# Reordering the last two steps of a software-pipelined three-layer block

### Which function is being tuned?

```
x = _layernorm(x + windowed_attention(x))           # layer 1: 16 heads of 16
x = _layernorm(x + cross_attention(x, ctx_1024))    # layer 2: 1 head of 256, causal
x = _layernorm(x + _L0_ffn_ref(x))                  # layer 3, below

for e in range(4):                                  # 4 groups of tokens
    xn = _layernorm(x[:, e*n:(e+1)*n], norm_w, norm_b)
    m = d // 2 ** e                                 # group e uses the first m features
    q, k, v = xm @ q_w[:, :m].T + q_b, ...          # xm = xn[..., :m]
attn = softmax(q k^T * d ** -0.5); attn_out = attn v  # 8 heads of 32
out_e = attn_out[:, sl, :m] @ o_w[:m, :m].T + o_b[:m]; padded; + x
```

### What does the change do?

For the steps in which stage A has run out (`draining`), of which only step 17 has C1 as well, VectorE computes XN before `divide3` instead of after it, and TensorE does `Z` before the second half of the output product over PT3, then both projections, then `C4`; ten idle products of that step are gone. In step 18, C2_last is put ahead of the wait for V3_plain, and the four idle products behind that wait are gone.

```diff
+        def draining(t):
+
+            return fixed(t) and t - LAG["A"] >= NB
...
+            def norm_XN(c1):
+
+                dve.wait_ge(proj3, 4 * c1 + 1)
+                for rows, k, t0, t1 in NESTED:
+                    nc.vector.tensor_scalar(XN[0:rows, k, t0:t1], bank_of("Z")[0:rows, k * S + t0:k * S + t1],
+                                            B3[0:rows, 0, k:k + 1], B3[0:rows, 1, k:k + 1],
+                                            ALU.mult, ALU.add).then_inc(xn_ready, 1)
...
+                if on("C1", t) and draining(t):
+                    norm_XN(c1)
                 if on("C", t):
                     divide3(c)
-                if on("C1", t):
-                    dve.wait_ge(proj3, 4 * c1 + 1)
...
+                if on("C1", t) and not draining(t):
+                    norm_XN(c1)
...
                 Pk(3)
+                if on("C", t):
+                    C2_last(t)
                 if last_one:
                     pe.wait_ge(v3_plain, NB)
-                    keep_busy(4, "m1")
-                if on("C", t):
-                    C2_last(t)
                 Pv(0)
...
                 scores(0, 1)
+                if on("C1", t) and draining(t):
+                    Z(t)
                 if on("C", t):
                     C3_products(t, 1)
                 scores(0, 2)
-                if on("C1", t):
+                if on("C1", t) and not draining(t):
                     Z(t)
+                if on("C1", t) and draining(t):
+                    C1_qk(t, "C1q", W3q)
+                    C1_qk(t, "C1k", W3k)
...
-                if last_one or second_last:
+                if last_one:
                     keep_busy(10, "m1")
                 if on("C", t):
                     C4(t)
                 products(1)
                 scores(3, 2)
                 products(2)
-                if on("C1", t):
+                if on("C1", t) and not draining(t):
                     C1_qk(t, "C1q", W3q)
                 products(3)
-                if on("C1", t):
+                if on("C1", t) and not draining(t):
                     C1_qk(t, "C1k", W3k)
```

### Where does the old version spend its time?

The page is one execution under the profiler, slowest core; times in us unless marked ns, Lnnn a source line. Parts: engine busy times, 40 slices in busy tenths (PEclk is TensorE's granted clock), DMA queues, the critical chain, the costliest instruction groups (busy, mean ns, idle before and its releaser), DMA issues.

```text
span 700.3 us, 17943 instructions
## 1 busy us (share of the span) xinstructions
PE 649.8 (93%) x6152; PEld 465.7 (66%) x6152; DVE 495.4 (71%) x1820; ACT 350.8 (50%) x788; POOL 278.8 (40%) x492
## 2 busy tenths in 40 slices
PE   7888899999999999999999999999999999979875
PEld 5456667767767776667776776677777676656543
DVE  4657386878678687778768777868868687866352
ACT  2134546564554646465463646455464646435421
POOL 3133445344235445434344544324444534414310
PEclk9899899999999999999999999999999999999998
DMA  8843325170613325060422516061332506100000
GB/s 273 241 140 109 103 68 160 38 205 32 189 51 96 118 75 165 31 210 30 147 79 75 150 55 186 31 184 56 117 94 79 164 31 193 35 17 16 1 16 16
DMA packets 46893, 71.38 MB, mean 102 GB/s; under 512 B 3760, under 2 KB 39280, under 8 KB 43760
## 3 DMA queue, kind: packets, MB, share of 16 engines
q1 hardware_dynamic: 46832, 70.67, 34.0%
HBM read 41.30 MB, written 29.36 MB: 101 GB/s over the span
## 4 chain that ended last, share of the span: by engine, by line
PE 60%; DVE 19%; issue 9%; ACT 6%; POOL 2%; DVEq 1%; ACTq 0%; POOLq 0%
PE misc L854 7%; PE acc L854 6%; PE acc L1114 4%; PE misc L860 4%; PE row_ps L921 4%; PE col_ps L1086 3%; ACT PT L580 3%; PE misc L1138 3%; PE row_ps L854 3%; PE row_ps L943 2%; PE misc L992 2%; PE acc L1061 2%; DVE nmax L667 2%; POOL rstd L429 2%; DVE Q L697 2%
## 5 line engine op out<-in xcount | busy, mean ns | idle before, releaser
L429 POOL TENSOR_TENSOR rstd<-vare,minus_half 128x2 f32<-128x2 f32 (+1 forms) x48 | 38.7, 805 | 196.7 <-DVE nmean L639 150.5
L712 DVE CUSTOM_DVE_ANT_0 unused<-row_ps,CST 128x256 f32<-128x256 f32 x256 | 92.6, 420 | 8.2 <-issue 7.8
L422 POOL TENSOR_TENSOR parts<-rest,parts 128x512 bf16<-128x512 f32 x32 | 42.2, 1319 | 134.0 <-ACT parts L486 134.0
L414 POOL TENSOR_SCALAR_AFFINE_SELECT PT<-PT 128x512 f32<-128x512 f32 x128 | 81.7, 638 | 0.0
L580 ACT ACTIVATE PT<-col_ps 128x512 f32<-128x512 f32 x128 | 69.7, 603 | 13.2 <-PE col_ps L1088 13.1
L745 DVE RECIPROCAL rsum<-acc 128x128 f32<-128x128 f32 (+1 forms) x64 | 36.9, 615 | 51.3 <-PE acc L1061 51.3
L854 PE MATMUL acc<-XT,W 128*128 128x256 f32 x256 | 67.6, 381 | 0.3 <-DMA XT<-in_xT 0.3
L702 DVE TENSOR_REDUCE nmax<-row_ps 128x4 f32<-128x512 f32 x64 | 43.4, 680 | 22.7 <-PE row_ps L916 22.6
L409 POOL TENSOR_TENSOR pool_fence<-minus_half 128x1 f32<-128x1 f32 x128 | 24.7, 193 | 69.9 <-ACT PT L580 69.2
L921 PE MATMUL row_ps<-K,Q 96*128 96x256 bf16 x256 | 50.0, 276 | 2.6 <-DVE nmax L712 2.0
L580 ACT ACTIVATE PT<-row_ps 128x512 f32<-128x512 f32 x64 | 38.4, 600 | 25.6 <-PE row_ps L1094 25.6
(11 more groups left out here) (167 smaller groups left out, 1709.5 us busy)
## 6 DMA issues: line engine op xcount, KB each, us to landing
stacks_dram<-parts SPq DMA_DIRECT2D x32, 384.0 KB, 4.5
Q<-stacks_dram SPq DMA_DIRECT2D x16, 768.0 KB, 5.6
K<-stacks_dram SPq DMA_DIRECT2D x16, 768.0 KB, 5.5
stacks_dram<-parts SPq DMA_DIRECT2D x32, 256.0 KB, 3.5
XT<-in_xT SPq DMA_DIRECT2D x16, 256.0 KB, 3.1
stacks_dram<-parts SPq DMA_DIRECT2D x32, 128.0 KB, 2.5
XR<-in_x SPq DMA_DIRECT2D x16, 256.0 KB, 2.5
CT<-in_ctxT SPq DMA_DIRECT2D x16, 256.0 KB, 3.0
```

The costliest lines, as they stand in the source:

```text
L414: nc.gpsimd.affine_select(p, p, [[0, 4], [1, P]], ALU.is_ge, fill_zero, base=0, channel_multiplier=-1).then_inc(select1, 1)
L422: nc.gpsimd.tensor_tensor(parts[:, i, 2, :, :].rearrange("p m t -> p (m t)"), rest[:, i, :], parts[:, i, 1, :, :].rearrange("p m t -> p (m ...
L429: nc.gpsimd.tensor_tensor(rstd[:, i:i + norms, :], vare[:, i:i + norms, :], minus_half[:, 0:2 * norms].rearrange("p (n q) -> p n q", q=2), ...
L712: last = nc.vector.tensor_tensor_reduce(unused[:, h, :], row_ps[:, (j + 1) % 2, u * S:u * S + S], mask_last[:], -1.0, 3.0e38, ALU.add, ALU ...
```

### How fast was the old version?

| what | value |
|---|---|
| time, 3 runs | 706.37 us median (703.09 to 707.87) |
| profiled execution | 702.05 us, span 700.3 us |
| busy share of the span | PE 93%, DVE 71%, ACT 50%, POOL 40% |
| chain that ended last | PE 60%, DVE 19%, issue 9%, ACT 6% |
| step 17 on PE | about 644 to 675 us |
| step 18 on PE | from 675.90 us (first layer-3 scores) |
| q, k projections of step 17 | 671.72, 1.47 us and 673.03, 1.47 us, after C4 |
| K3's copy on ACT ends | 675.39 us |
| step 18: four idle products, then C2_last on PE | 679.23, 1.04 us and 680.20, 0.70 us |
| step 18: last maxima, split on DVE | 680.95, 0.69 us and until 682.12 us |
| granted clock, 640 to 694 us | 1.00 in each of ten stretches |
| granted clock, 694 to 700 us | 0.65, PE without work |

### What was predicted before the run?

The prediction took the waits of sequence 15's serial chain to set the end. V3_plain 1.1 us earlier and 1.0 + 0.66 us of work removed brought the turn 2.9 us forward: 706.37 - 2.9 = 703.5 us, 8 in 10 between 700.6 and 706.6.

### Faster or slower?

New time over old: 0.9966, so close to no change.

The changed kernel takes 702.57 us (median of 17 runs, 699.29 to 705.41), the kernel before in the same comparison 704.55 us (17 runs, 702.57 to 707.87). The ratio is 0.9966 with a 95% interval of 0.9953 to 0.9979: 0.34% faster, 2.4 us, between 1.5 and 3.3 us (the medians alone differ by 1.98 us). The forecast was 2.9 us and 703.5 us.

What follows compares the result with a forecast made beforehand.

Steps and rivals of the forecast that it cites:

- Step 17: Second-last step: XN starts 2.6 us earlier, K3 is there 4.1 us earlier, C4 hardly later, first layer-3 scores 3.6 us earlier.
- What of that survives: Last step: V3_plain, third in ScalarE's order after OUT and X2x, ends only 1.1 us earlier, at 678.1 instead of 679.18.
- Step 18: Last step: with four idle products and C2_last no longer behind V3_plain's wait, the turn starts near 679.35 instead of 682.27.
- The five idle products: Last step, between V3_plain and the turn of the maxima: they run from 678.2 to 679.3.
- The way to a slower kernel: Last step: TensorE idles about 676.4 to 678.2, the clock falls, 6.5 us of matmuls take twice as long: +3.6 us, 710.0 us.

### Why was the prediction right, and which of its terms was mis-sized?

The kernel became 0.34% faster (interval 0.21 to 0.47%), 2.4 us, where 2.9 us were forecast. The sign is right, and 2.9 us lie within the measured 1.5 to 3.3 us.

The main cause of the gain: in the last step the turn of the layer-3 maxima (TensorE's transpose of the row maxima, which gates all that is left) starts 2.1 us earlier, counted from the end of Z2's activations in the step before (14.56 us instead of 16.64 us). Of these, 1.2 us come from the new order of step 17, which lets ScalarE's copy V3_plain end earlier, and 0.9 us from the work taken out between V3_plain and the turn (2.17 us from one to the other instead of 3.09). The main cause of its not being more: the granted clock of TensorE falls to a half for some three microseconds just there. With TensorE kept busy by idle products that wait for nothing, V3_plain to the turn took 1.14 us, the clock stayed at 1.00, and the same code gained 3.1 us of the tail and ran at 0.9958 of the time before (interval 0.9937 to 0.9978). The tail is the time from the end of Z2's activations to the start of the last OUT activation, 31.15 us in the kernel before.

That the absolute forecast of 703.5 us came within 0.9 us of the measured 702.57 is in part luck: its base, 706.37 us from three runs, was 1.8 us above the 704.55 us of the comparison, and that partly made up for a gain forecast too large.

- **Step 17, right.** XN was to start 2.6 us earlier, K3 to be ready 4.1 us earlier, C4 to start where it was, and the first scores of the last step to start 3.6 us earlier. Relative to Z2 the trace has 2.67, 4.03 and 3.87 us, and C4 starts 0.19 us later.
- **What of that survives, right.** Only 1.1 us were to reach V3_plain, because ScalarE makes this copy after the other sequence's OUT and X2x, and those hang on C4 and its norm, which did not move. The trace has 1.16 us. With the new order of step 17 alone, and TensorE kept busy, the tail shrank by 1.15 us, from 31.15 to 30.00 us: nearly three quarters of K3's gain end in a wait.
- **Step 18, right in mechanism.** The turn was to be gated by the wait for V3_plain and the five idle products behind it, which no longer have four idle products and C2_last among them. With the turn put ahead of that wait and the five left out, it came another 2.1 us earlier than in the changed kernel (12.45 us after Z2).
- **The five idle products, mis-sized.** This is the term of the sum that failed. It had them run from 678.2 to 679.3, 1.1 us at full clock, and the turn start at 679.35. They ran at half clock, 0.43 us each instead of 0.21 and 2.1 us in all, and the turn started at 680.19 when Z2's end is set to where it was before. The tail shrank by 1.82 us in one trace (mean granted clock 0.60 from 680 to 684 us) and 1.92 us in a second (0.50 from 680 to 682 us) instead of 2.9.
- **The way to a slower kernel, half right.** The forecast named this fall, ahead of time and at this place, as the change's strongest danger, but left it out of the sum, and priced it at 6.5 us for all matmuls left. It counted 1.8 us of idling behind C2_last (1.7 were measured), and not the 1.0 us ahead of it. In the changed kernel the clock was back when the scores began, and the price was about 1.3 us: 29.33 - 28.07, of which 1.0 us on the idle products and 0.3 us behind them. Where the five were left out, with the turn ahead of the wait, the clock stayed at 0.50 to 692 us in the traced run, and the work behind the turn took 3.6 us more; so the danger was real for a neighbour of this kernel.
- **The cause of the fall.** In the changed kernel TensorE has 0.7 us of work (C2_last) in the 3.4 us between the end of C1_v, the v projection, at 677.6 and V3_plain's end at 680.96. Filling that gap with eleven idle products was the only difference to the run whose clock stayed at 1.00; filling the gap of 3.4 us that the new order of step 17 alone leaves brought its tail from 32.27 to 30.00 us. The Trainium skill, page "TensorE: Matmul & The Clock Gate", section "What's actually happening", says that a gate lets the array run at 1.2 or at 2.4 GHz depending on how busy it has been; the granted 0.50 and 1.00 and the 0.43 and 0.21 us of one idle product agree.
- **The halves don't add up by themselves.** Step 17's order alone lengthened the tail by 1.1 us, as the clock fell. C2_last moved and the four idle products taken out, alone, shortened it by 0.19 us: there VectorE's split of the maxima, 0.42 us in the kernel before, took 1.64 us beside GpSimd's additions, which hid the rest. Neither half alone changed the time clear of the noise (ratios 0.9990, interval 0.9963 to 1.0017, and 1.0005, interval 0.9983 to 1.0026). Together they gave 1.8 to 1.9 us of the tail.

### What carries over to other kernels?

A stage that is freed early is worth only what the next wait on the path lets through: follow it over each engine's own order, here to a copy that ScalarE does third, before summing. When work or filler is removed from a serial tail, look at what TensorE then does in the hole, and try products there that wait for nothing and write a bank nobody holds (28.07 us of tail here instead of 29.33). Filler placed behind a wait leaves the hole open and then stands on the path: here five products, which took 2.1 us together at half clock. Two halves of a change may pay only together, as here, where neither did alone. For an effect of 2 us in 700, measure from an event ahead of the change to an event behind it in the trace, and not the span. Here the medians of the timed runs moved roughly as the tails did: by -3.2 against -3.1 us with the gap filled, -0.5 against -0.6 with the turn first, +0.4 against +1.1 and +0.3 against -0.2 for the two halves.

### What did the runs show of the hardware that was not expected?

- The granted clock fell to 0.50 although TensorE was not idle for more than 1.7 us at a time just before: it idled 1.0 us, worked 0.7 us (C2_last) and idled 1.7 us, in both traces of the changed kernel and in the one with the turn first.
- A fall lasted differently long: under 4 us in the changed kernel, about 7 us with the new order of step 17 alone (0.50 from 680 to 684 us, still 0.59 on average from 684 to 686 us), and ten in the run with the turn first, 0.50 from 682 to 692 us, with TensorE listed as busy for all of 684 to 692 us.
- A fall between 660 and 664 us (mean granted clock 0.57 and 0.59), in work that no kernel here changes, showed in two of eight traces (the first of the changed kernel, and step 17's order with the gap filled). In the first of them Z2 ended 2.94 us later than before, of which 1.30 us were already there ahead of the fall; such falls are one source of the several microseconds by which executions of one kernel differ.
- A VectorE subtraction of 128x64 elements took 1.22 us beside a GpSimd addition and 0.22 us alone, and a cast 0.42 us instead of 0.20 us, in one trace.
